# A fused attention, convolution and expert kernel: the replication product between two weighings, one bias row added to x on GpSimd, x's products behind the z products

## The chip, the cores and the metric

The kernel runs on the 8 cores of one Trainium2 chip. Each core works on one image of the batch and shares nothing with the others. The time is device time in microseconds (us) of the slowest core.

## The reference

Each image has 16x16 tokens of 96 channels in f32. The program is one transformer-like block:

```python
x = x + conv(ln_c(x), ...)        # bi-level attention, then two depthwise 3x3 convolutions
t = t + ffn(ln_t(t), ...)         # 4 experts of 384 hidden units, the best 2 of 4 by gate
# inside conv, per image:
xc  = 4x4 means of x;  attn = softmax(q k^T * scale) over 16 windows; xo = attn @ v
idx = top 4 windows;   yo = softmax(Q Kg^T * scale) @ Vg       # 8 heads of 12, fine attention
xn  = dwconv3x3(repeat(xo, 4x4), dwx_w, dwx_b)                 # the coarse map, spread out
z   = 0.5 * xn + 0.5 * yo
z   = dwconv3x3(z, dw_w, dw_b);  z = pw_w z + pw_b
```

## The kernel before

The tokens are held as two chunks of 128. All instructions are put in their engine's order by hand, and semaphores tie the engines together. TensorE (PE) runs its list in that order: a product whose operand is late holds back all that stand behind it. In places where it would wait, filler products (`keep_warm`, 512 columns of bf16 ones) are written into the list.

The part that the change touches goes as follows. The names are those of the code, and L numbers are those of the profile.

- **Scores.** Four pairs of heads t = 0 to 3. `scores_a(t)` (L714) makes the scores in one layout, VectorE (DVE) takes their row maxima (L501, one instruction for a pair), `lower(t, 0)` and `lower(t, 1)` (L725) subtract the maxima, and `scores_b(t)` (L738, with `lower(t, 1)` as its first part) makes them in the layout that is used. `scores_b` begins with a wait until `lower(t, 0)` has finished (`half_lowered`). ScalarE (ACT) then takes the exponentials (L357): heads 0 to 5 whole, heads 6 and 7 by chunks, in the order 6 and 7 of chunk 0, 6 and 7 of chunk 1.
- **Coarse path.** The coarse attention's output `xo` (L770) is scaled on ACT (L377), laid out by heads on GpSimd (POOL, L306, `xo_diag`), and replicated by PE for the nine taps (L792 and L793, into bank 0, which head 0's scores held before). DVE multiplies the result by the tap weights (L512, L514).
- **Weighing.** `weigh(g, c)` (L747) multiplies the probabilities of the four heads of group g, chunk c, by the values: 8 passes, each on a 32-column part of the array. The sums of group 0 go to SBUF on DVE (L519), those of group 1 on ACT (L386). `by_token(g)` (L755) turns them, and DVE divides by the denominators (L523, L525, `fine`).
- **The map z.** Its bank gets `bias` of `up_a` and of `upb_sb` (L805, four products) and last the turned `fine` (L816). ACT copies chunk 0 to `z_mid` (L390), DVE chunk 1 (L531).
- **Convolution with the pointwise product.** The nine taps of both chunks are shared out: five go to PE with weights multiplied in beforehand (`PE_TAPS`, L833), the others are summed on DVE (L543, L546) and ACT (L396) into `z_acc`, which `pointwise` (L838) multiplies. Taps with j = 0 read `z_left`, a shifted copy that ACT makes (L400). The same banks 6 and 7 (`CONV`) also get x itself (L813, identity times `x_mid`), and the row of the depthwise bias through the pointwise weights (L822). `x_mid` is complete early (POOL, L293 and L294).
- **After it** ACT loads the table of the GELU (L403), squares the result (L406), POOL takes the root (L317), DVE normalises (L554), and the expert layer follows, PE after PE product (L864 to L876).

POOL has, behind `xo_diag`, the splitting of the experts' weights `w1` (L312, L314), which is used at the start of the expert layer.

Of the kernel before, what the change touches and what calls it, by code (L numbers as in the profile page):

```python
# [7 lines left out]
ALU = mybir.AluOpType  # L8
ACT = mybir.ActivationFunctionType
# [4 lines left out]
P = 128  # L14
# [35 lines left out]
PE_TAPS = [4, 1, 3, 6, 0]  # L50
PE_STEPS = [(1, 4), (0, 1), (1, 1), (0, 4), (0, 3), (0, 6), (0, 0), (1, 6), (0, None), (1, 3), (1, 0), (1, None)]
DVE_STEPS = [(0, 7), (0, 5), (0, 2), (1, 5), (0, 8), (1, 8), (1, 2)]
ACT_STEP = (1, 7)


WARM_START, WARM_RSTD, WARM_TURN, WARM_HEAD, WARM_MAP, WARM_NORM, WARM_NORM_LAST, WARM_ROUND = 9, 1, 1, 1, 1, 5, 2, 1
TAPS_A = P // NWIN
# [22 lines left out]
def metaformer_image(nc, x, ind, choose, upc, upb, qk, wv_from, small, w1, w2, b2, out):  # L80
    ctx = ExitStack()
    with ctx:
        def sb(name, shape, dt=F32):
            return ctx.enter_context(nc.sbuf_tensor(name, shape, dt))

        def sem(name):
            return ctx.enter_context(nc.semaphore(name))
# [69 lines left out]
        xs2 = sb("xs2", [P, CHUNKS, C])  # L157
        x_mid = sb("x_mid", [P, CHUNKS, COLS])

# [21 lines left out]
        def bank(i):  # L181
            return ps[:, i, :]
# [5 lines left out]
        VC_AT, SC_AT = TOK, 2 * NWIN  # L188
        CONV, ZMAP = (6, 7), (2, 3)
        XT2, GATE, UP = (0, 1), 6, (2, 3, 4, 5)  # L190

# [26 lines left out]
        pv_psum, pv_copied_first, pv_copied, pvT_psum, den_done, fine_done = [sem(n) for n in ("pv_psum", "pv_copied_first", "pv_copied", "pvT_psum", "den_done", "fine_done")]  # L218
        z_psum, z_done, z_shifted, pw_psum = [sem(n) for n in ("z_psum", "z_done", "z_shifted", "pw_psum")]
        pw_mean_done, pw_centred, x_centred = [sem(n) for n in ("pw_mean_done", "pw_centred", "x_centred")]  # L220
        conv_step = [sem(f"conv_step_{c}") for c in range(CHUNKS)]
# [45 lines left out]
        def _(pool):  # L267
# [33 lines left out]
            for n, k in enumerate(PE_TAPS):  # L301
# [21 lines left out]
        def _(act):  # L323
# [35 lines left out]
            def exps(h):  # L359
# [17 lines left out]
            nc.scalar.activation(xo_own[:, :, :].rearrange("p h d -> p (h d)"), bank(COARSE)[:, 0:C], ACT.Identity,  # L377
                                 scale=ec_rec[:, 0:1]).then_inc(xo_scaled, 1)
            for h in range(HEADS - 2):
                exps(h)  # L380
# [8 lines left out]
            act.wait_ge(z_zero, 2)  # L389
            nc.scalar.activation(z_mid[:, 1:1 + CROWS, :], bank(ZMAP[0])[0:C, 0:P].rearrange("c (i j) -> c i j", j=SIDE), ACT.Copy).then_inc(z_done, 1)  # L390

            c, k = ACT_STEP
            first = z_mid[:, k // 3 + CROWS * c:k // 3 + CROWS * c + CROWS, :]
            act.wait_ge(small_in, 16)
            act.wait_ge(z_done, CHUNKS)
            nc.scalar.activation(z_acc[:, CROWS * c:CROWS * c + CROWS, :], first, ACT.Identity,  # L396
                                 scale=small_sb[0:C, S_DW + k:S_DW + k + 1]).then_inc(conv_step[c], 1)

            act.wait_ge(z_done, CHUNKS)
            nc.scalar.activation(z_left[:, 1:1 + SIDE, 1:SIDE], z_mid[:, 1:1 + SIDE, 0:SIDE - 1], ACT.Copy).then_inc(z_shifted, 1)  # L400
# [19 lines left out]
        def _(dve):  # L420
# [95 lines left out]


            dve.wait_ge(pv_psum, 1)
            nc.vector.tensor_copy(pv_sb[:, 0, :], bank(PV[0])[:, 0:TOK]).then_inc(pv_copied_first, 1)  # L519
            for g in range(2):  # L520
# [9 lines left out]
            dve.wait_ge(z_zero, 2)  # L530
            nc.vector.tensor_copy(z_mid[:, 1 + CROWS:1 + SIDE, :], bank(ZMAP[1])[0:C, 0:P].rearrange("c (i j) -> c i j", j=SIDE)).then_inc(z_done, 1)  # L531

            dve.wait_ge(z_done, CHUNKS)
            dve.wait_ge(small_in, 16)
# [95 lines left out]
        def _(pe):  # L630
# [101 lines left out]
            def scores_b(t):  # L732
                pe.wait_ge(half_lowered, 2 * t + 2)
                lower(t, 1)
                for c in range(CHUNKS):
                    for h in (2 * t, 2 * t + 1):
                        rows, _ = head_rows(h)
                        ins = nc.tensor.matmul(bank(SCORES[h])[:, TOK * c:TOK * c + TOK], kq_st[rows, t, 0, P * c:P * c + P],  # L738
                                               kq_st[rows, t, 1, :], start=False, stop=True, skip_group_check=True)
                        if c == CHUNKS - 1:  # L740
                            ins.then_inc(b_psum, 1)
# [10 lines left out]
            def by_token(g):  # L752
                pe.wait_ge((pv_copied_first, pv_copied)[g], 1)
                for c in range(CHUNKS):
# [14 lines left out]
            pe.wait_ge(vc_done, 1)  # L769
            nc.tensor.matmul(bank(COARSE)[:, 0:C], ecT[:, :], vc[:, :], start=True, stop=True).then_inc(xo_psum, 1)  # L770
            pe.wait_ge(neg_ready, 1)
            pe.wait_ge(a_max, 2)
# [6 lines left out]
            pe.wait_ge(xo_scaled, 1)  # L779
            pe.wait_ge(v_ready, 1)  # L780
            scores_a(3)
# [4 lines left out]
            pe.wait_ge(a_max, HEADS)  # L786
            lower(3, 0)
            pe.wait_ge(xo_done, 1)
            pe.wait_ge(upc_in, 16)
# [4 lines left out]
                             start=True, stop=True).then_inc(rep_psum, 1)  # L794
            scores_b(3)
            weigh(0, 0)
            weigh(0, 1)
            weigh(1, 0)
# [10 lines left out]
            bias(upb_sb[:, B_W:B_W + C], upb_sb[:, B_A:B_A + TOK], False)  # L809
            pe.wait_ge(x_centred, CHUNKS)  # L810
            pe.wait_ge(x_columns, 2)
            for c in range(CHUNKS):
                nc.tensor.matmul(bank(CONV[c])[:, 0:COLS], ident[:, :], x_mid[:, c, :], start=True, stop=False)  # L813
            pe.wait_ge(fine_done, 2)
            for c in range(CHUNKS):
                nc.tensor.matmul(bank(ZMAP[c])[0:C, 0:P], fine[:, c, :, :].rearrange("p h d -> p (h d)"), ident[:, :],  # L816
                                 start=False, stop=True, skip_group_check=True).then_inc(z_psum, 1)
            pe.wait_ge(small_in, 16)
            pe.wait_ge(pw_centred, 1)
            pe.wait_ge(pw_column, 1)  # L820
            for c in range(CHUNKS):
                nc.tensor.matmul(bank(CONV[c])[:, 0:COLS], small_sb[:, S_DWB:S_DWB + P], pw_mid[:, :], start=False, stop=False)  # L822
            keep_warm(WARM_MAP, WARM_LATER)

            pe.wait_ge(z_done, CHUNKS)
            pe.wait_ge(taps_ready, len(PE_TAPS))

            def convolve(c, k):
                i, j = TAPS[k]
                if j == 0:  # L830
                    pe.wait_ge(z_shifted, 1)
                src = (z_left if j == 0 else z_mid)[:, i + CROWS * c:i + CROWS * c + CROWS, :]
                nc.tensor.matmul(bank(CONV[c])[:, 0:COLS], src.rearrange("c i j -> c (i j)"), tap_w[:, PE_TAPS.index(k), :], start=False, stop=False)  # L833
# [6 lines left out]

            for c, k in PE_STEPS:
                if k is None:
                    pointwise(c)
                else:
                    convolve(c, k)
# [157 lines left out]
```

## Time and profile before

| what | us |
|---|---|
| runs, one execution each | 49.99, 50.06, 41.73 |
| profiled execution | 41.7 |
| span of its slowest core (6), first to last instruction | 40.0 |
| spans of the other cores | 39.6 to 39.9 |
| mean granted TensorE clock of the cores | 0.991 to 1.000 |
| PE busy in that span | 36.6 (91%) |
| DVE, ACT, POOL busy | 25.1, 20.9, 18.7 |

Of the profiled time, 1.7 us lie around the span. The profile page gives busy time by engine, the chain of work that ended last and the costliest groups; the timeline gives instructions in order of time, where neighbours of one kind are merged. An f32 product is made in two passes, and each pass is one instruction of the trace: L816's two products are four rows. "PEld" is the load of the weights, which overlaps the pass before it. The start of a row is exact; the end of a PE row is modelled.

### The profile page before, as it was taken

To read this page: it belongs to the slowest core of one execution; us is meant where nothing else is said; L and a number is where in the kernel's file an instruction comes from. 1 tells how busy PE (TensorE), PEld (TensorE's weight loads), DVE (VectorE), ACT (ScalarE), POOL (GpSimd) and SP (SyncE) were. 2 spreads that over 40 slices of the span, in tenths; PEclk is the share of its full clock that TensorE was granted. 3 is DMA by queue.
4 is the path that set the end of the run, shared out by engine and by line. 5 is a ranking of instruction groups with operands and counts; after the bars stand their busy time and mean duration, and the time that the engine had idled before them with its cause. 6 is when DMAs were issued, how large, how long until landed. Compare 5 with 4: busy or idle time off the path is not lost.

```text
span 40.0 us, 894 instructions; the slowest of 8 cores (39.6 to 40.0 us)
## 1 busy us (share of the span) xinstructions
PE 36.6 (91%) x305; PEld 29.1 (73%) x305; DVE 25.1 (63%) x98; ACT 20.9 (52%) x55; POOL 18.7 (47%) x37
## 2 busy tenths in 40 slices
PE   1999999999998999999999999999999999999600
PEld 1333379997775997764499899647999999999400
DVE  0868686488959999640362795187501789996600
ACT  0297026378977099949220699434683454343000
POOL 3996770694899549999970000740088000000000
PEclk9999999999999999999999999999999999999999
DMA  0160696968998730000000000000000000000021
GB/s 0 28 161 0 142 80 193 272 168 275 286 169 197 235 122 17 8 0 0 0 0 0 0 0 8 0 0 0 16 0 0 0 0 0 0 0 0 0 62 37
DMA packets 1828, 2.47 MB, mean 62 GB/s; under 512 B 720, under 2 KB 1584, under 8 KB 1824
## 3 DMA queue, kind: packets, MB, share of 16 engines
q1 hardware_dynamic: 1616, 2.34, 26.0%
q10 hardware_dynamic: 208, 0.09, 0.8%
q8 instruction: 2, 0.03, 0.3%
q14 instruction: 2, 0.02, 0.1%
HBM read 2.33 MB, written 0.10 MB: 61 GB/s over the span
## 4 chain that ended last, share of the span: by engine, by line
PE 92%; DVE 1%; issue 1%
PE ps L637 16%; PE ps L876 13%; PE ps L725 7%; PE ps L833 6%; PE ps L747 5%; PE ps L864 4%; PE ps L665 4%; PE ps L714 4%; PE ps L865 4%; PE ps L867 4%; PE ps L672 3%; PE ps L738 3%; PE ps L805 2%; PE ps L755 1%; PE ps L650 1%; PE ps L674 1%
## 5 line engine op out<-in xcount | busy, mean ns | idle before, releaser
L637 PE MATMUL ps<-const-bfloat16-1.0 128*128 128x512 bf16 (+1 forms) x20 | 7.2, 496 | 0.8 <-PEq L989 0.8
L876 PE MATMUL ps<-w_sb,hid 128*128 128x96 f32 x48 | 6.6, 269 | 0.0
L417 ACT ACTIVATE hid<-ps 128x256 f32<-128x256 f32 x12 | 4.5, 384 | 3.7 <-PE ps L867 3.7
L876 PEld LDWEIGHTS ps<-w_sb,hid 128*128 128x128 f32 x48 | 6.1, 191 | 0.0
L357 ACT ACTIVATE probs<-ps 128x512 f32<-128x512 f32 (+1 forms) x10 | 4.5, 513 | 1.5 <-PE ps L738 1.5
L637 PEld LDWEIGHTS ps<-const-bfloat16-1.0 128*128 128x128 bf16 x20 | 2.5, 128 | 3.5 <-issue 2.7
L501 DVE TENSOR_REDUCE row_max<-ps 128x4 fp32r<-128x1024 f32 x4 | 4.6, 1216 | 0.4 <-PE ps L714 0.4
L864 PE MATMUL ps<-t_hi,w_hi 97*128 97x256 f32 x12 | 4.2, 353 | 0.0
L314 POOL TENSOR_TENSOR w_lo<-w_sb,w_hi 97x384 fp32r<-97x384 f32 x4 | 4.0, 1006 | 0.3
L725 PE MATMUL ps<-neg_ident,row_max 64*128 64x128 f32 x32 | 3.4, 289 | 0.2
L865 PE MATMUL ps<-t_hi,w_lo 97*128 97x256 f32 x12 | 3.3, 281 | 0.0
L317 POOL TENSOR_TENSOR rstd<-var_eps,half_power 128x1 f32<-128x1 f32 x2 | 1.1, 565 | 4.5 <-ACT squares L406 4.4
L867 PE MATMUL ps<-t_lo,w_hi 97*128 97x256 f32 x12 | 3.2, 279 | 0.0
L725 PEld LDWEIGHTS ps<-neg_ident,row_max 64*128 64x128 f32 x32 | 2.4, 184 | 0.9 <-issue 0.4
L320 POOL TENSOR_TENSOR g_exp<-euler,g_in 128x8 f32<-128x8 f32 x1 | 1.7, 1654 | 2.7 <-DVE g_in L587 2.7
L302 POOL TENSOR_SCALAR tap_w<-pw_mid,small_sb 96x98 f32<-96x98 f32 x5 | 2.6, 538 | 0.1
L615 DVE SCALAR_TENSOR_TENSOR acc<-ps,mix,acc 128x96 f32<-128x96 f32 x8 | 2.2, 311 | 0.8 <-PE ps L876 0.6
L312 POOL CAST w_hi<-w_sb 97x384 fp32r<-97x384 f32 x4 | 2.0, 507 | 1.0 <-DMA w_sb<-in_w 1.0
L352 ACT ACTIVATE kq_st<-ps 128x512 fp32r<-128x512 f32 x4 | 2.2, 598 | 0.4 <-PE ps L674 0.4
L864 PEld LDWEIGHTS ps<-t_hi,w_hi 97*128 97x128 f32 x12 | 2.3, 191 | 0.1
L865 PEld LDWEIGHTS ps<-t_hi,w_lo 97*128 97x128 f32 x12 | 2.3, 190 | 0.0
L867 PEld LDWEIGHTS ps<-t_lo,w_hi 97*128 97x128 f32 x12 | 2.2, 188 | 0.0
(163 smaller groups left out, 81.0 us busy)
## 6 DMA issues: line engine op xcount, KB each, us to landing
w_sb<-in_w SPq DMA_DIRECT2D x1, 672.0 KB, 8.7
w_sb<-in_w SPq DMA_DIRECT2D x1, 576.0 KB, 9.4
upc_sb<-in_upc SPq DMA_DIRECT2D x1, 248.0 KB, 3.9
b_sb<-in_b SPq DMA_DIRECT2D x1, 192.0 KB, 9.5
choose_b<-in_choose SPq DMA_DIRECT2D x1, 112.0 KB, 3.4
ind_b<-in_ind SPq DMA_DIRECT2D x1, 104.0 KB, 1.9
small_sb<-in_small SPq DMA_DIRECT2D x1, 103.7 KB, 3.2
out<-acc SPq DMA_DIRECT2D x2, 48.0 KB, 1.5
```

Of the source, the lines that this page charges most:

```text
L302: nc.gpsimd.tensor_scalar(tap_w[:, n, :], pw_mid[0:C, :], small_sb[0:C, S_DW + k:S_DW + k + 1], None, ALU.mult).then_inc(taps_ready, 1)
L314: nc.gpsimd.tensor_tensor(w1_lo[:, some, :], w1_sb[:, some, :], w1_hi[:, some, :].bitcast(F32), ALU.subtract).then_inc(w1_parts, 1)
L357: nc.scalar.activation(probs[:, h, some, :], scores[:, some, :], ACT.Exp, scale=SCALE).then_inc(exp_done, 1)
L417: nc.scalar.activation(hid[:, n, :], bank(UP[n % len(UP)])[:, 0:TOK], ACT.Gelu).then_inc(hid_done, 1)
L501: nc.vector.tensor_reduce(row_max[:, h:h + heads, :].rearrange("p h c -> p (h c)"), some, AX.X, ALU.max).then_inc(a_max, heads)
L637: nc.tensor.matmul(bank(k)[:, 0:blocks * P], ones(P), ones(blocks * P), start=True, stop=True)
L725: ins = nc.tensor.matmul(dst[:, :, P * c + at:P * c + at + HALF], row_max[at:at + HALF, h, c:c + 1].to_broadcast([HALF, P]), neg_ident[at: ...
L833: nc.tensor.matmul(bank(CONV[c])[:, 0:COLS], src.rearrange("c i j -> c (i j)"), tap_w[:, PE_TAPS.index(k), :], start=False, stop=False)
L864: nc.tensor.matmul(dst, w1_hi[:, n, :], t2_hi[:, :], start=True, stop=False)
L865: nc.tensor.matmul(dst, w1_lo[:, n, :], t2_hi[:, :], start=False, stop=False)
L867: nc.tensor.matmul(dst, w1_hi[:, n, :], t2_lo[:, :], start=False, stop=True).then_inc(up_psum, 1)
L876: ins = nc.tensor.matmul(bank(Y[e][c])[:, C * c:C * c + C], hid[:, n, P * c:P * c + P], w2_sb[:, n, :], start=(j == 0 and (c == 0 or Y[e][ ...
```

## The change

The replication products (L792, L793) move from in front of `scores_b(3)` to a place behind `weigh(0, 0)` and `weigh(0, 1)`, ahead of `weigh(1, 0)`. On DVE the copy of the first group's sums moves ahead of the two multiplications by tap weights. The depthwise bias row is now made once, by one product behind L770 into a free part of bank 7 (`row_psum`), copied to SBUF by ACT behind L377 (`row_copied`) and added to `x_mid` for both chunks by POOL behind `xo_diag` (`x_row`, 128 x 196 elements). The third pair's `scores_a` waits for the copy. The products of x stand behind the z products and read `x_row`; the two bias products and the one filler product ahead of the convolution are gone. The first two taps wait for chunk 0 of the map alone, the next two for chunk 1, the fifth for the shifted copy; the order of the taps is changed to suit.

```diff
-PE_STEPS = [(1, 4), (0, 1), (1, 1), (0, 4), (0, 3), (0, 6), (0, 0), (1, 6), (0, None), (1, 3), (1, 0), (1, None)]
+PE_STEPS = [(0, 4), (0, 1), (1, 4), (1, 1), (0, 3), (0, 0), (0, 6), (1, 6), (0, None), (1, 3), (1, 0), (1, None)]
+ALONE, SHIFTED = 2, 4
...
 (POOL, behind xo_diag and ahead of w1's parts)
+            pool.wait_ge(x_centred, CHUNKS)
+            pool.wait_ge(x_columns, 2)
+            pool.wait_ge(row_copied, 1)
+            nc.gpsimd.tensor_tensor(x_row[:, :, :], x_mid[:, :, :], dwb_row[:, :].unsqueeze(1).to_broadcast([P, CHUNKS, COLS]),
+                                    ALU.add).then_inc(x_ready, 1)
...
 (ACT, behind xo_own and ahead of the exponentials)
+            act.wait_ge(row_psum, 1)
+            nc.scalar.activation(dwb_row[:, :], bank(VPROJ)[:, ROW_AT:ROW_AT + COLS], ACT.Copy).then_inc(row_copied, 1)
...
 (DVE, behind the memsets)
+            dve.wait_ge(pv_psum, 1)
+            nc.vector.tensor_copy(pv_sb[:, 0, :], bank(PV[0])[:, 0:TOK]).then_inc(pv_copied_first, 1)
             dve.wait_ge(rep_psum, 1)
             ... up_a, upb_sb ...
-            dve.wait_ge(pv_psum, 1)
-            nc.vector.tensor_copy(pv_sb[:, 0, :], bank(PV[0])[:, 0:TOK]).then_inc(pv_copied_first, 1)
...
 (PE, behind xo_psum)
+            pe.wait_ge(small_in, 16)
+            pe.wait_ge(pw_centred, 1)
+            pe.wait_ge(pw_column, 1)
+            pe.wait_ge(v_ready, 1)
+            nc.tensor.matmul(bank(VPROJ)[:, ROW_AT:ROW_AT + COLS], small_sb[:, S_DWB:S_DWB + P], pw_mid[:, :], start=True,
+                             stop=True).then_inc(row_psum, 1)
...
             pe.wait_ge(xo_scaled, 1)
-            pe.wait_ge(v_ready, 1)
+            pe.wait_ge(row_copied, 1)
             scores_a(3)
...
             lower(3, 0)
+            scores_b(3)
+            weigh(0, 0)
+            weigh(0, 1)
             pe.wait_ge(xo_done, 1)
             ... the two replication products ...
-            scores_b(3)
-            weigh(0, 0)
-            weigh(0, 1)
             weigh(1, 0)
             weigh(1, 1)
...
-            pe.wait_ge(x_centred, CHUNKS)
-            pe.wait_ge(x_columns, 2)
-            for c in range(CHUNKS):
-                nc.tensor.matmul(bank(CONV[c])[:, 0:COLS], ident[:, :], x_mid[:, c, :], start=True, stop=False)
             pe.wait_ge(fine_done, 2)
             ... the z products ...
-            for c in range(CHUNKS):
-                nc.tensor.matmul(bank(CONV[c])[:, 0:COLS], small_sb[:, S_DWB:S_DWB + P], pw_mid[:, :], start=False, stop=False)
-            keep_warm(WARM_MAP, WARM_LATER)
-
-            pe.wait_ge(z_done, CHUNKS)
+            pe.wait_ge(x_ready, 1)
+            for c in range(CHUNKS):
+                nc.tensor.matmul(bank(CONV[c])[:, 0:COLS], ident[:, :], x_row[:, c, :], start=True, stop=False)
+
             pe.wait_ge(taps_ready, len(PE_TAPS))
...
-            for c, k in PE_STEPS:
+            pe.wait_ge(z_done[0], 1)
+            for n, (c, k) in enumerate(PE_STEPS):
+                if n == ALONE:
+                    pe.wait_ge(z_done[1], 1)
+                if n == SHIFTED:
+                    pe.wait_ge(z_shifted, 1)
```

## Rows read from the trace of the kernel before

**Rows 1.** The page: busy tenths of PE and granted clock, 40 slices of 1 us.
```profile
PE   1999999999998999999999999999999999999600
PEclk9999999999999999999999999999999999999999
```

**Rows 2.** The chain that ended last: start us, us, what.
```profile
0.83 4.21 PE ps L637 x10
...
12.63 0.14 issue
...
22.08 0.42 PE ps L822 x4
22.50 0.22 PE ps L637
```

**Rows 3.** Timeline of PE, 13 to 20 us: start us, us, engine, line, tiles, shape, count.
```profile
13.01 0.48 PE L714 MATMUL ps<-kq_st 64*128 64x256 f32 x4
...
14.93 0.96 PE L725 MATMUL ps<-neg_ident,row_max 64*128 64x128 f32 x8
...
15.46 0.44 PE L725 MATMUL ps<-neg_ident,row_max 64*128 64x128 f32 x4
...
16.07 0.44 PE L725 MATMUL ps<-neg_ident,row_max 64*128 64x128 f32 x4
16.43 0.46 PE L792 MATMUL ps<-xo_diag,upc_sb 128*128 128x96 f32 x2
...
17.09 0.44 PE L725 MATMUL ps<-neg_ident,row_max 64*128 64x128 f32 x4
...
17.75 2.01 PE L747 MATMUL ps<-probs,v_aug 128*32 128x256 f32 x32
...
18.64 0.90 PE L747 MATMUL ps<-probs,v_aug 128*32 128x256 f32 x12
...
19.69 0.44 PE L755 MATMUL ps<-ident_sb,pv_sb 128*128 128x128 f32 x2
```

**Rows 4.** Timeline of DVE, 11 to 22 us.
```profile
11.39 4.62 DVE L501 TENSOR_REDUCE row_max<-ps 128x4 fp32r<-128x1024 f32 x4 [0.41 <-PE ps L714]
...
17.38 0.23 DVE L514 TENSOR_TENSOR upb_sb<-ps,upb_sb 16x96 f32<-16x96 f32 x1
...
21.06 0.26 DVE L525 TENSOR_TENSOR fine<-ps,den_rec 128x96 f32<-128x96 f32 x1
```

**Rows 5.** Timeline of ACT, 17 to 21 us.
```profile
17.86 1.21 ACT L357 ACTIVATE probs<-ps 128x256 f32<-128x256 f32 x4 [0.55 <-PE ps L738]
...
19.83 0.38 ACT L386 ACTIVATE pv_sb<-ps 128x256 f32<-128x256 f32 x1 [0.76 <-PE ps L747]
```

**Rows 6.** Timeline of ACT and POOL around 13 us.
```profile
12.73 0.34 ACT L377 ACTIVATE xo_own<-ps,ec_rec 128x96 f32<-128x96 f32 x1 [0.28 <-PE ps L770]
...
13.20 0.35 POOL L306 TENSOR_TENSOR xo_diag<-xo_own,ind_b 128x96 f32<-128x96 f32 x1
...
14.58 0.51 POOL L312 CAST w_hi<-w_sb 97x384 fp32r<-97x384 f32 x1 [1.03 <-DMA w_sb<-in_w]
15.17 1.00 POOL L314 TENSOR_TENSOR w_lo<-w_sb,w_hi 97x384 fp32r<-97x384 f32 x1
```

**Rows 7.** Timeline of all engines, 21 to 25 us.
```profile
21.40 0.47 PEld L816 LDWEIGHTS ps<-ident_sb,fine 128*96 128x96 f32 x4
...
22.12 0.29 DVE L531 COPY z_mid<-ps 96x128 f32<-96x128 f32 x1 [0.80 <-PE ps L816]
...
22.56 1.03 PE L833 MATMUL ps<-tap_w,z_mid 96*128 96x98 f32 x8
...
22.81 0.39 ACT L400 ACTIVATE z_left<-z_mid 96x240 f32<-96x240 f32 x1
23.21 1.28 ACT L403 ACT_TABLE_LOAD   x1
...
24.75 0.25 ACT L406 ACTIVATE squares<-ps 128x97 f32<-128x97 f32 x1
```

More of the change, by code:

```diff
@@ L50 @@
 PE_TAPS = [4, 1, 3, 6, 0]
-PE_STEPS = [(1, 4), (0, 1), (1, 1), (0, 4), (0, 3), (0, 6), (0, 0), (1, 6), (0, None), (1, 3), (1, 0), (1, None)]
+PE_STEPS = [(0, 4), (0, 1), (1, 4), (1, 1), (0, 3), (0, 0), (0, 6), (1, 6), (0, None), (1, 3), (1, 0), (1, None)]
+ALONE, SHIFTED = 2, 4
 DVE_STEPS = [(0, 7), (0, 5), (0, 2), (1, 5), (0, 8), (1, 8), (1, 2)]
 ACT_STEP = (1, 7)
-WARM_START, WARM_RSTD, WARM_TURN, WARM_HEAD, WARM_MAP, WARM_NORM, WARM_NORM_LAST, WARM_ROUND = 9, 1, 1, 1, 1, 5, 2, 1
+WARM_START, WARM_RSTD, WARM_TURN, WARM_HEAD, WARM_NORM, WARM_NORM_LAST, WARM_ROUND = 9, 1, 1, 1, 5, 2, 1
 TAPS_A = P // NWIN
@@ L157, in metaformer_image @@
         xs2 = sb("xs2", [P, CHUNKS, C])
-        x_mid = sb("x_mid", [P, CHUNKS, COLS])
+        x_mid, x_row = sb("x_mid", [P, CHUNKS, COLS]), sb("x_row", [P, CHUNKS, COLS])
+        dwb_row = sb("dwb_row", [P, COLS])
         squares = sb("squares", [P, CHUNKS, C + 1])
@@ L189, in metaformer_image @@
         CONV, ZMAP = (6, 7), (2, 3)
+        ROW_AT = VC_AT + C
         XT2, GATE, UP = (0, 1), 6, (2, 3, 4, 5)
@@ L218, in metaformer_image @@
         pv_psum, pv_copied_first, pv_copied, pvT_psum, den_done, fine_done = [sem(n) for n in ("pv_psum", "pv_copied_first", "pv_copied", "pvT_psum", "den_done", "fine_done")]
-        z_psum, z_done, z_shifted, pw_psum = [sem(n) for n in ("z_psum", "z_done", "z_shifted", "pw_psum")]
-        pw_mean_done, pw_centred, x_centred = [sem(n) for n in ("pw_mean_done", "pw_centred", "x_centred")]
+        z_psum, z_shifted, pw_psum = [sem(n) for n in ("z_psum", "z_shifted", "pw_psum")]
+        z_done = [sem(f"z_done_{c}") for c in range(CHUNKS)]
+        pw_mean_done, pw_centred, x_centred, row_psum, row_copied, x_ready = [
+            sem(n) for n in ("pw_mean_done", "pw_centred", "x_centred", "row_psum", "row_copied", "x_ready")]
         conv_step = [sem(f"conv_step_{c}") for c in range(CHUNKS)]
@@ L389, in _ @@
             act.wait_ge(z_zero, 2)
-            nc.scalar.activation(z_mid[:, 1:1 + CROWS, :], bank(ZMAP[0])[0:C, 0:P].rearrange("c (i j) -> c i j", j=SIDE), ACT.Copy).then_inc(z_done, 1)
+            nc.scalar.activation(z_mid[:, 1:1 + CROWS, :], bank(ZMAP[0])[0:C, 0:P].rearrange("c (i j) -> c i j", j=SIDE), ACT.Copy).then_inc(z_done[0], 1)
             c, k = ACT_STEP
@@ L394, in _ @@
             act.wait_ge(small_in, 16)
-            act.wait_ge(z_done, CHUNKS)
+            act.wait_ge(z_done[0], 1)
+            act.wait_ge(z_done[1], 1)
             nc.scalar.activation(z_acc[:, CROWS * c:CROWS * c + CROWS, :], first, ACT.Identity,
                                  scale=small_sb[0:C, S_DW + k:S_DW + k + 1]).then_inc(conv_step[c], 1)
-            act.wait_ge(z_done, CHUNKS)
             nc.scalar.activation(z_left[:, 1:1 + SIDE, 1:SIDE], z_mid[:, 1:1 + SIDE, 0:SIDE - 1], ACT.Copy).then_inc(z_shifted, 1)
@@ L530, in _ @@
             dve.wait_ge(z_zero, 2)
-            nc.vector.tensor_copy(z_mid[:, 1 + CROWS:1 + SIDE, :], bank(ZMAP[1])[0:C, 0:P].rearrange("c (i j) -> c i j", j=SIDE)).then_inc(z_done, 1)
-            dve.wait_ge(z_done, CHUNKS)
+            nc.vector.tensor_copy(z_mid[:, 1 + CROWS:1 + SIDE, :], bank(ZMAP[1])[0:C, 0:P].rearrange("c (i j) -> c i j", j=SIDE)).then_inc(z_done[1], 1)
+            dve.wait_ge(z_done[0], 1)
+            dve.wait_ge(z_done[1], 1)
             dve.wait_ge(small_in, 16)
@@ L817, in _ @@
                                  start=False, stop=True, skip_group_check=True).then_inc(z_psum, 1)
-            pe.wait_ge(small_in, 16)
-            pe.wait_ge(pw_centred, 1)
-            pe.wait_ge(pw_column, 1)
+            pe.wait_ge(x_ready, 1)
             for c in range(CHUNKS):
-                nc.tensor.matmul(bank(CONV[c])[:, 0:COLS], small_sb[:, S_DWB:S_DWB + P], pw_mid[:, :], start=False, stop=False)
-            keep_warm(WARM_MAP, WARM_LATER)
-            pe.wait_ge(z_done, CHUNKS)
+                nc.tensor.matmul(bank(CONV[c])[:, 0:COLS], ident[:, :], x_row[:, c, :], start=True, stop=False)
             pe.wait_ge(taps_ready, len(PE_TAPS))
@@ L829, in convolve @@
                 i, j = TAPS[k]
-                if j == 0:
-                    pe.wait_ge(z_shifted, 1)
                 src = (z_left if j == 0 else z_mid)[:, i + CROWS * c:i + CROWS * c + CROWS, :]
```

## The prediction

> **What bounds the kernel now.** I began with the page's two rows of tenths [rows 1]: PE is busy for 8 or 9 tenths of every slice from the second to the thirty-seventh, at a granted clock of 9 tenths or more throughout. That alone says little, because fillers are busy time too. The chain that ended last [rows 2] is nearly all PE, and one of its pieces, 0.22 us just ahead of the convolution, is a filler; where a filler stands, PE had a wait to cover, and something else set the pace. So I asked at each place that the change touches what the next product really waited for, in the timelines.
>
> There are four such places, and the pace passes from engine to engine:
>
> 1. Up to 16.0 us DVE sets it. The four maxima run back to back, 4.62 us from 11.39 [rows 4], so the last ends at 16.01, and `lower(3, 0)` starts at 16.07 [rows 3].
> 2. From 16.07 to 19.69 it is PE's own list: four intervals between starts [rows 3]. 16.07 to 17.09 is `lower(3, 0)` with the replication, 1.02. 17.09 to 17.75 is the rest of `scores_b(3)`, 0.66. 17.75 to 18.64 is the weighing of group 0, 0.89. 18.64 to 19.69 is group 1, 1.05. The exponentials end at 17.86 + 1.21 = 19.07 [rows 5]. A weigh is two sets of passes, 0.22 each (0.89 / 4), so `weigh(1, 1)` could have started at 18.64 + 0.44 = 19.08; its first set started at 19.16, which is the end of the row of three sets at 18.64 (19.54) less one set's length. That length is the weigh row's end, 17.75 + 2.01 = 19.76, less its last start of 19.38 (19.16 + 0.22). PE stood 0.08 to 0.10 for ACT, no more.
> 3. From 19.69 to the map, PE and the two copying engines meet almost exactly. ACT's copy of group 1 ends at 20.21 [rows 5], `fine` at 21.06 + 0.26 = 21.32 [rows 4], and the weights of the z product load at 21.40 [rows 7].
> 4. In the convolution DVE's copy of the map ends at 22.41 and the first tap starts at 22.56. ACT then makes `z_left`, to 23.20, loads its table to 24.49, and squares chunk 0 at 24.75, the row without an idle time, so nothing outside ACT held it [rows 7].
>
> **The replication.** Before, it stands in a place where PE has something to wait for. `scores_b` starts with a wait for PE's own `lower`. Where nothing is between them, as in pair 2, the starts of `lower(2, 0)` and `lower(2, 1)` are 15.46 - 14.93 = 0.53 apart; in pair 3, with the replication between, 1.02 [rows 3]. So taking it out gains 0.49 there, though its own stretch is 17.09 - 16.43 = 0.66. The exponentials of heads 6 and 7 start as much earlier: 17.86 less 0.49 is 17.37, and ACT is free at 17.31 (the row's 0.55 of idle) [rows 5]. They would end at 18.58.
>
> Behind the weighing of group 0 it costs its stretch again. The trace doesn't show it there; the nearest row is that stretch, 0.66. A lower bound is four bare passes, 0.42, as L822's four take in the chain [rows 2]. An upper one is 0.66 and 0.07 more for leaving the weighing's 32-column pattern: the last set of weighing started at 19.38 and the next full product at 19.69, 0.31, where sets follow each other at 0.22, and part of that, 0.02, is rounding. I take 0.66, since it holds the same two products with the same change of shape between them.
>
> PE's sum from 16.07 to `by_token(0)` is then 0.53 + 0.66 + 0.89 + 0.66 + 0.95 = 3.69, where 0.95 is 1.05 without the stand of 0.10, as the exponentials end at 18.58 and `weigh(1, 1)` comes at 16.07 + 0.53 + 0.66 + 0.89 + 0.66 + 0.44 = 19.25. Before it was 19.69 - 16.07 = 3.62. So the move gives +0.07, with ends of -0.17 and +0.14. ACT gains half a microsecond and PE can't use it: it is now 0.6 late for exponentials that are done.
>
> The rows show that a change of the array's shape is not free: the full product after the weighing comes about 0.3 after the last set, against 0.22 within. The Trainium skill (TensorEngine Tiling (Array Packing), Tiling Modes, Key Properties) says that a change of tiling mode drains the engine. Counted by it, the old order has five changes between L738 of pair 2 and `by_token(0)`, the new one four, since L793 and the weighing behind it share the 32-column mode; at 0.07 each the sum would be 0.00 where the rows give +0.07.
>
> **DVE beside it.** Its copy of group 0 now stands ahead of the two multiplications, and it waits for a product that is done 0.6 before the replication, so it delays nothing. Replication ends near 18.15 + 0.66 = 18.81 by starts; the two multiplications ended 17.61 - 17.09 = 0.52 after that point before [rows 3, 4], so they end at 19.33, ahead of the first bias product, which follows `by_token(0)` at 19.76. If that cover went, the bias product would wait, one for one.
>
> **The bias row.** The new product costs half of L822's four passes, 0.21 [rows 2], at a place where PE has 0.14 of idle in the chain before `lower(0, 0)` [rows 2]; so between 0 and 0.07 of it shows, plus up to 0.07 if the shape change counts. Queued behind it are `lower(0, 0)` and `scores_a(2)`. The latter ends at 13.49, and DVE's third maximum starts at 11.39 + 2 x 1.155 = 13.70 [rows 3, 4]; from PE's end to DVE's start about 0.14 passes (that leaves 0.07 of cover). So the maxima slip by 0 to 0.07; I take 0.03. Whether it slips less than nothing I exclude, as nothing is taken away there.
>
> The copy on ACT follows L377, which ends at 13.07, and costs about the same, 0.34: 13.41 [rows 6]. `scores_a(3)` waits for it, but stands behind `scores_b(0)`, whose products come after 13.49 [rows 3], so it is covered; the first exponentials come later still. POOL's addition has 196 elements a partition. The nearest rows are 96 elements in 0.35 and 384 in 1.00 [rows 6], which gives about 0.57 by the line between them. It starts at 13.55 and ends at 14.12, in the 1.03 that POOL waits for the experts' weights until 14.58. Without that cover the splitting of `w1` would slip by 0.57, and it is not needed before the expert layer. Cost: nothing. Its bounds are 0.35 and 1.00, and even the latter ends at 14.55.
>
> **The products around the map.** Before, x's products filled the time in which DVE made `fine`. Now PE stands there: `fine` ends at 21.32, the next load can follow 0.05 later, as a load follows DVE's copy of the map at 22.41 (first tap at 22.56, 0.10 after its load). So the z products start at 21.47 against 21.50 or so before. That is nothing, and the map moves by what came before it.
>
> Behind them go 0.42 of x's products where 0.42 of the old bias and 0.22 of filler were [rows 2]. PE can take the first tap at about 22.34 in place of 22.56, since chunk 0 of the map is enough. But the fifth tap waits for `z_left`, which ends at 23.20 and depends on DVE's copy as before. The four taps ahead of it take 8 passes, 0.87, so they ended at 22.56 + 0.87 = 23.43 before; now the fifth can start at 23.20 + 0.15 = 23.35. The 0.22 shrink to 0.08. And even these reach the end only if squares of chunk 0 could start earlier, while ACT comes to them straight from `z_left` and its table [rows 7]. I count 0, with 0.08 as the other end.
>
> **The sum.** +0.07 (replication) + 0.03 (row) + 0 (map) + 0 (convolution) = +0.10. The ends are -0.17 - 0.08 = -0.25 and +0.14 + 0.14 = +0.28. The profiled execution took 41.7, 40.0 of it the span; 41.8 is my time. Of the three runs shown one, at 41.73, agrees with the profiled one; the median, 49.99, belongs to two runs that do not, and my number is for executions like the profiled one, whose rows it is made from. A difference of under 2%, 0.83 us, can't be told from none with this kernel.
>
> **Rivals.**
>
> - *The replication vanishes in the wait for the exponentials.* Then `weigh(1, 1)` is set by ACT, at 18.58 + 0.09 = 18.67 in place of 19.16: -0.49, with the convolution's 0.08 -0.57, so 41.1. For it: the exponentials do come that much earlier. Against it: PE has no such wait left; by starts it is at 18.15 with the weighing of group 0 done, and would have to replicate in 0.08 to meet it. Chance 0.06.
> - *The replication costs its bare passes.* -0.17 and some of the 0.08: 41.45. For it: one change of shape less, and the 0.66 were measured around two changes. Chance 0.17.
> - *The early row decides.* The new product and its two changes of shape hold `lower(0, 0)` for 0.2 and more, the third maximum slips with it, and everything after DVE's maxima too. It decides from 0.07 of delay on, one for one. With the replication at its upper end: +0.14 + 0.3, so 42.1. For it: the cover is 0.07 only. Chance 0.10.
> - *The clock.* The filler and two bias products go, and PE stands for `fine`, for the map and for `z_left`. If it falls to the lower of its two levels there, each of the convolution's 24 passes, 0.105 [rows 2], takes twice as long: +2.5, so 44.2. The price shows in the fillers: 4.21 for ten at the start, 0.22 for one later [rows 2]. It decides from 0.83 / 0.105, 8 passes at the lower level. Against it: the new stands are 0.3, 0.1 and 0.1 long in a stretch that is otherwise full, and the clock stays up in the page's last slices, where PE is at 6 tenths and then at none [rows 1]. Chance 0.04. Of this the Trainium skill (TensorE: Matmul & The Clock Gate, Part 4: PE-mode transpose) says that transposes don't count as busy in the same way; there are four passes of them behind the weighings, which no row here tells from others.
> - *The change doesn't do what it says*, as the wait for `z_left` undoes the split of the taps: that is my forecast for this part.
>
> **How the numbers follow.** The forecast, 41.6 to 42.0, has 0.61, the rivals 0.06, 0.17, 0.10 and 0.04, and 0.02 stay for a cover that I misread. Only the clock passes 2% upwards for sure, and some 0.01 of the early row; nothing that I can work out passes it downwards, but the 0.02 I put there. The range has to take in 41.45 with a run's scatter and the early row: 41.2 to 42.2 leaves out the clock and half of the first rival.
>
> **What would show it.** In the changed kernel: `lower(3, 0)` to `lower(3, 1)` at 0.53; exponentials of heads 6 and 7 without idle ahead of them and ending near 18.6; the replication between 18.15 and 18.81; no PEld wait on ACT's probabilities; `by_token(0)` 3.69 after `lower(3, 0)`; z's load waiting for `fine`; the fifth tap waiting for `z_left`; squares of chunk 0 straight behind the table load. I would be wrong if the replication were much shorter there, if `lower(0, 0)` came over 0.15 later after the first maximum, or if fillers elsewhere, 5 before the first transposition, stretched.

## The result: 0.17 us later where every core's clock rises, and a median of 46.18

Against the kernel before, the changed kernel takes 1.0042 of the time (95% interval 1.0025 to 1.0059): 41.89 to 41.99 us in place of 41.73 to 41.89. The median of its 8 executions is 46.18 and that of the kernel before, in as many, 41.83, because in four and in three of them at least one core took 48 us or more; in the one of these that was traced, TensorE stayed at 1.2 GHz up to 27 us. Such executions are left out of the ratio.

The profiled execution is one with such a core, core 6. I read the change on core 5, whose TensorE ran at the higher level from 6.3 us on and whose span, 40.4, is the longest of the other seven. First its PE, 12 to 20.5 us; the columns are those of [rows 3], which it answers.

```profile
12.46 0.46 PE L783 MATMUL ps<-vc,ecT 16*128 16x96 f32 x2
12.84 0.46 PE L788 MATMUL ps<-pw_mid,small_sb 97*128 97x98 f32 x2
13.24 0.44 PE L738 MATMUL ps<-neg_ident,row_max 64*128 64x128 f32 x4
...
16.51 0.96 PE L738 MATMUL ps<-neg_ident,row_max 64*128 64x128 f32 x8
17.31 0.45 PE L751 MATMUL ps<-kq_st 64*128 64x256 f32 x4
17.70 1.07 PE L760 MATMUL ps<-probs,v_aug 128*32 128x256 f32 x16
18.70 0.46 PE L814 MATMUL ps<-xo_diag,upc_sb 128*128 128x96 f32 x2
19.09 0.26 PE L815 MATMUL ps<-xo_diag,upc_sb 128*16 128x96 f32 x1
19.10 0.42 PE L760 MATMUL ps<-probs,v_aug 128*32 128x256 f32 x3
19.18 0.25 PE L815 MATMUL ps<-xo_diag,upc_sb 128*16 128x96 f32 x1
19.26 1.03 PE L760 MATMUL ps<-probs,v_aug 128*32 128x256 f32 x13
20.22 0.44 PE L768 MATMUL ps<-ident_sb,pv_sb 128*128 128x128 f32 x2
```

The bias row's product (L788) pushes `lower(0, 0)` (now L738) to 0.78 after the product of the coarse path. From `lower(3, 0)` to `by_token(0)` it is 20.22 - 16.51 = 3.71, where 3.69 was forecast. The last replication product (L815, 16 columns wide) and the first passes of the weighing behind it take turns in the rows from 19.09 to 19.26. The four maxima and the exponentials on DVE and ACT, and POOL's addition, answer [rows 4 to 6]:

```profile
11.67 4.79 DVE L513 TENSOR_REDUCE row_max<-ps 128x4 fp32r<-128x1024 f32 x4 [0.43 <-PE ps L727]
...
13.34 0.25 ACT L390 ACTIVATE dwb_row<-ps 128x98 f32<-128x98 f32 x1
...
13.77 0.57 POOL L316 TENSOR_TENSOR x_row<-x_mid,dwb_row 128x196 f32<-128x196 f32 x1
...
14.52 4.50 ACT L367 ACTIVATE probs<-ps 128x512 f32<-128x512 f32 x10 [0.92 <-PE ps L751]
14.53 0.50 POOL L322 CAST w_hi<-w_sb 97x384 fp32r<-97x384 f32 x1 [0.19 <-DMA w_sb<-in_w]
```

The maxima take 4.79 in place of 4.62 [rows 4]. ACT has no idle among its ten exponentials, which end at 19.02, 1.20 before `by_token(0)` at 20.22 in the fence above; before, it was 19.69 - 19.07 = 0.62 [rows 3, 5]. The lead is there and unused. POOL's addition took 0.57 and ended at 14.34, ahead of the weights' landing. The part around the map, same core, answers [rows 7]:

```profile
21.90 0.46 PEld L831 LDWEIGHTS ps<-ident_sb,fine 128*96 128x96 f32 x4 [0.37 <-DVE fine L537]
...
22.62 0.29 DVE L543 COPY z_mid<-ps 96x128 f32<-96x128 f32 x1 [0.77 <-PE ps L831]
...
22.84 1.08 PE L842 MATMUL ps<-tap_w,z_mid 96*128 96x98 f32 x8
...
23.34 0.39 ACT L412 ACTIVATE z_left<-z_mid 96x240 f32<-96x240 f32 x1
23.74 1.28 ACT L415 ACT_TABLE_LOAD   x1
23.77 0.97 PEld L842 LDWEIGHTS ps<-tap_w,z_left 96*128 96x128 f32 x8
...
25.04 0.20 ACT L415 ACTIVATE table<-const-float32-1.0 128x1 f32<-128x1 f32 x1
25.17 0.25 ACT L418 ACTIVATE squares<-ps 128x97 f32<-128x97 f32 x1
```

The first tap starts 0.22 after DVE's copy starts (0.44 in [rows 7]), the fifth tap's load stands directly behind the shifted copy, and the squares come 1.44 after that copy's end where it was 1.55.

Since cores start their first maximum at different times (10.97 to 11.39 before), I measure from that start. Over cores whose clock rose, each distance repeats to 0.01 or 0.02:

| kernel | first maximum to `by_token(0)` | to squares of chunk 0 | sum |
|---|---|---|---|
| before | 8.29 | 5.06 | 13.35 |
| changed | 8.55 | 4.94 | 13.49 |

So the change costs 0.26 up to `by_token(0)` and gives back 0.12 behind it, 0.14 in all. From the squares to the end of DVE's last sum in the expert layer it is 13.24 to 13.26 before and 13.29 to 13.30 after, 0.04 more. That part comes with the bias row: e2_row below, which has the row alone, shows 13.29 to 13.30 as well, while e1_replication and e3_taps stay at 13.23 to 13.26. The GELUs start 0.81 apart in place of 0.80; why stays open. With it the rows give 0.14 + 0.04 = 0.18, where the ratio gives 0.17.

### The profile page after: what moved, and what is told of

It is laid out like the page before. It is cut to its first block, busy times and chain, and to the rows that moved or that the text cites. A ratio compares the mean times of both kernels' runs of the same rounds, so it can differ in the third digit from the quotient of the medians.

```text
span 48.7 us, 890 instructions; the slowest of 8 cores (39.7 to 48.7 us)
## 1 busy us (share of the span) xinstructions
PE 45.1 (93%) x301; PEld 36.1 (74%) x302; DVE 25.5 (52%) x98; ACT 21.2 (43%) x56; POOL 19.1 (39%) x38
## 3 DMA queue, kind: packets, MB, share of 16 engines
q1 hardware_dynamic: 1616, 2.34, 20.5%
## 4 chain that ended last, share of the span: by engine, by line
PE 92%; DVE 2%; issue 1%
PE ps L650 13%; PE ps L890 11%; PE ps L738 8%; PE ps L678 6%; PE ps L760 6%; PE ps L727 5%; PE ps L842 5%; PE ps L685 5%; PE ps L751 4%; PE ps L878 4%; PE ps L881 3%; PE ps L879 3%; PE ps L687 2%; PE ps L715 2%; PE ps L831 1%; PE ps L788 1%
## 5 line engine op out<-in xcount | busy, mean ns | idle before, releaser
L650 PE MATMUL ps<-const-bfloat16-1.0 128*128 128x512 bf16 (+1 forms) x18 | 6.6, 507 | 0.9 <-PEq L1003 0.8
L738 PE MATMUL ps<-neg_ident,row_max 64*128 64x128 f32 x32 | 4.7, 390 | 0.2
L738 PEld LDWEIGHTS ps<-neg_ident,row_max 64*128 64x128 f32 x32 | 4.2, 320 | 0.7 <-PE ps L738 0.6
L760 PE MATMUL ps<-probs,v_aug 128*32 128x256 f32 x32 | 3.1, 508 | 0.0
L727 PE MATMUL ps<-kq_st 64*128 64x256 f32 x16 | 3.1, 481 | 0.0
L685 PE MATMUL ps<-kq_part,chooser 112*128 112x256 f32 x8 | 3.0, 494 | 0.0
L751 PE MATMUL ps<-kq_st 64*128 64x256 f32 x16 | 2.9, 465 | 0.0
```

The lines of the kernel that those rows point to most:

```text
L650: nc.tensor.matmul(bank(k)[:, 0:blocks * P], ones(P), ones(blocks * P), start=True, stop=True)
L685: ins = nc.tensor.matmul(bank(STACK[t])[:, TOK * n:TOK * n + TOK], chooser[:, 2 * i + n, :], kq_part[:, g, n, :], start=(n == 0), stop=(n ...
L738: ins = nc.tensor.matmul(dst[:, :, P * c + at:P * c + at + HALF], row_max[at:at + HALF, h, c:c + 1].to_broadcast([HALF, P]), neg_ident[at: ...
L760: ins = nc.tensor.matmul(bank(PV[g])[VCOL * k:VCOL * k + VCOL, 0:TOK], v_aug[:, c, 4 * g + k, :], probs[:, 4 * g + k, c, :], start=(c == 0 ...
```

## The experiments

Two theories stood. A, read from the rows above: the early bias row costs 0.16 or 0.17 by delaying the third maximum, the replication 0.09, and the taps give back 0.11. B: the sizes of the prediction, or one part as the whole. Of e1, e2 and e3 each has one part alone, and e5 leaves one part out. The two numbers given for a run are the distances of the table, first maximum to `by_token(0)` and `by_token(0)` to the squares.

**e1_replication**: the kernel before with the replication behind `weigh(0, 1)` and DVE's copy ahead.


> The kernel before with the replication alone moved behind group 0's weighing, and DVE's copy ahead of its two multiplications. Theory A, by the new trace (L738 to L768 is 3.71 us where L725 to L755 was 3.62): +0.09 us, ratio 1.002. Theory B, that the move is the whole of the slowdown: +0.17, ratio 1.004. Theory C, that the exponentials' lead is used: below 0.995. In all, heads 6 and 7 should be exponentiated 0.5 us earlier.


Measured: 1.0023 (0.9989 to 1.0057); 8.38 and 5.06 on all eight cores. From core 0:
```profile
11.08 4.61 DVE L501 TENSOR_REDUCE row_max<-ps 128x4 fp32r<-128x1024 f32 x4 [0.41 <-PE ps L714]
...
13.71 4.54 ACT L357 ACTIVATE probs<-ps 128x512 f32<-128x512 f32 x10 [0.94 <-PE ps L738]
...
17.94 0.46 PE L795 MATMUL ps<-xo_diag,upc_sb 128*128 128x96 f32 x2
...
19.46 0.44 PE L755 MATMUL ps<-ident_sb,pv_sb 128*128 128x128 f32 x2
```
The replication alone costs 0.09. The ratio's interval holds both 1 and theory B's 1.004; the rows decide. ACT is done at 18.25, and `by_token(0)` comes at 19.46: theory C has its lead and no use for it.

**e2_row**: the kernel before with the row alone.
```diff
+ (PE, behind xo_psum)    matmul(bank(VPROJ)[:, ROW_AT:...], small_sb[:, S_DWB:...], pw_mid)
+ (ACT, POOL)             dwb_row, x_row = x_mid + dwb_row
- (PE, behind z products) the two bias products
```


> The kernel before with the bias row alone: one product behind L770, the copy on ACT, the addition on POOL; x's products stay ahead of the z products, the filler stays, the two bias products go. Theory A: lower(0, 0) comes 0.18 later after L770, the four maxima take 4.78 in place of 4.62, and the end is 0.16 late, ratio 1.004. Theory B, the prediction's size: +0.03, ratio 1.001. If the product's delay were caught by a cover, the maxima would stay at 4.62.


Measured: 1.0052 (1.0030 to 1.0073); 8.46 and 5.06. Core 0:
```profile
11.22 4.78 DVE L511 TENSOR_REDUCE row_max<-ps 128x4 fp32r<-128x1024 f32 x4 [0.42 <-PE ps L724]
...
12.00 0.46 PE L780 MATMUL ps<-vc,ecT 16*128 16x96 f32 x2
12.39 0.46 PE L785 MATMUL ps<-pw_mid,small_sb 97*128 97x98 f32 x2
12.78 0.44 PE L735 MATMUL ps<-neg_ident,row_max 64*128 64x128 f32 x4
```
The row costs 8.46 - 8.29 = 0.17 by itself up to `by_token(0)`, since the delay of `lower(0, 0)` isn't caught ahead of the third maximum, and 0.04 in the expert layer; the ratio's 0.22 holds both. Taking 0.42 us of bias products from behind the map gives nothing as long as the taps keep their wait: the second distance is 5.06 in both kernels.

**e3_taps**: the kernel before without the filler, with the new order and split waits.
```diff
-            keep_warm(WARM_MAP, WARM_LATER)
-            pe.wait_ge(z_done, CHUNKS)
+            pe.wait_ge(z_done[0], 1)   # chunk 1 at the third tap, z_shifted at the fifth
```


> The kernel before with only the filler gone and the taps in the new order with their waits split; both x and bias products stay where they are. Theory A, by the new trace (by_token(0) to the squares of chunk 0 is 4.95 where it was 5.06): -0.11 us, ratio 0.997, and the fifth tap waits for the shifted copy. Theory B, the prediction's: squares of chunk 0 are held by ACT's table load, so 0, ratio 1.000.


Measured: 0.9995 (0.9973 to 1.0017); 8.29 and 4.97. The rows show 0.09 gained, theory A's in kind; the ratio can't tell it from none.

**e5_no_replication**: the changed kernel with the replication back in its old place.


> The changed kernel with the replication back in front of scores_b(3) and DVE's copy behind the multiplications. Theory A: +0.16 (row) - 0.11 (taps) = +0.05 against the kernel before, ratio 1.001. Theory B, that the move is the whole: 1.000 or less. Theory C, that row and move share a cost: as slow as the changed kernel, 1.004.


Measured: all six executions, 50.27 to 51.84, had a core at the lower clock level, and the ratio of 1.2043 (1.2019 to 1.2067) speaks of that and not of the edit. On the other seven cores of the profiled one it is 8.46 and 4.94, theory A: 13.35 + 0.17 - 0.12 = 13.40. With e1 and e2 the parts add up: 0.09 + 0.17 + (4.94 - 5.06) = 0.14, as measured.

**e8_row_in_wait**: the changed kernel with the row's product between `lower(2, 0)` and `lower(2, 1)`, its copy on DVE behind the maxima and POOL's addition behind the split weights.
```diff
             lower(2, 0)
+            ... matmul(bank(REPLICA)[:, ROW_AT:...], small_sb[:, S_DWB:...], pw_mid) ...
             scores_b(2)
```


> The changed kernel with the bias row's product moved into the wait between lower(2, 0) and lower(2, 1), its copy on DVE behind the maxima and the addition on POOL behind the split weights. Theory A, the early product costs by its place (it delays the third maximum): the maxima take 4.62 again and lower(3, 0) comes 0 to 0.1 late, so 0.07 to 0.17 less than the changed kernel, ratio to the kernel before 1.000 to 1.002. Theory B, a full-shape product between two half-shape ones costs the same anywhere, 0.17: ratio 1.004. Left out of neither: all outputs are computed.


Measured: median 50.37 of six, one of them with no low clock, at 42.16, too few for a ratio; 8.47 and 4.95 on six cores. Core 0:
```profile
14.54 0.44 PE L738 MATMUL ps<-neg_ident,row_max 64*128 64x128 f32 x4
14.91 0.46 PE L802 MATMUL ps<-pw_mid,small_sb 97*128 97x98 f32 x2
15.30 0.44 PE L738 MATMUL ps<-neg_ident,row_max 64*128 64x128 f32 x4
```
The two `lower`s are 0.76 apart where they were 0.53, so PE's wait for itself hides 0.16 of the 0.39 that the product takes there. The maxima are back at 4.62, and the row costs 8.47 - 8.38 = 0.09 in place of 0.17. Place counts for about half of it; theory B's "the same anywhere" fell, and so did the hope for nothing.

**e6_left_first** and **e7_table_early** follow the part that gained. Both are e3_taps with ACT's shifted copy ahead of its tap; e7 also has the dummy GELU, which loads the table, behind the copy of group 1's sums.


> e3_taps (the kernel before with no filler and the split taps) with ACT's two steps behind the map swapped: the shifted copy first, its tap second. The fifth tap then has its operand 0.4 us earlier and PE has no wait there. Theory A: ACT's table load holds the squares of chunk 0 as soon as PE is ahead, since it still stands behind both steps; they start 4.97 us after by_token(0) as in e3_taps, ratio 0.999. Theory B: PE and DVE set them, 4.75 to 4.85, ratio 0.996.

> e6_left_first with the GELU table loaded in ACT's wait ahead of the map (behind the copy of group 1's sums), where it stands 1.7 us. Theory A, ACT held the squares: they start near 4.80 after by_token(0), bounded by DVE's steps, -0.25 us against the kernel before, ratio 0.994. Theory B, the table load is not on the path: same as e6_left_first. If the table had to be loaded again behind the copies, the squares would come later than 5.06.


Measured, each ratio from only two executions with no low clock: e6 0.9949 (0.9907 to 0.9991), 8.29 and 4.95; e7 0.9943 (0.9909 to 0.9977), 8.29 and 4.91. So e6 stayed near its theory A, 4.97, and far from 4.75 to 4.85. ACT in e7, core 6:
```profile
19.89 0.38 ACT L388 ACTIVATE pv_sb<-ps 128x256 f32<-128x256 f32 x1 [0.76 <-PE ps L749]
20.30 1.28 ACT L389 ACT_TABLE_LOAD   x1
21.59 0.20 ACT L389 ACTIVATE table<-const-float32-1.0 128x1 f32<-128x1 f32 x1
21.97 0.27 ACT L393 ACTIVATE z_mid<-ps 96x128 f32<-96x128 f32 x1 [0.17 <-PE ps L818]
22.59 0.40 ACT L400 ACTIVATE z_left<-z_mid 96x240 f32<-96x240 f32 x1 [0.35 <-DVE z_mid L532]
22.90 0.39 ACT L401 ACTIVATE z_acc<-z_mid,small_sb 96x128 f32<-96x128 f32 x1
24.67 0.25 ACT L407 ACTIVATE squares<-ps 128x97 f32<-128x97 f32 x1 [1.38 <-PE ps L836]
```
The table load fits into ACT's old stand and is not repeated. ACT now stands 1.38 for PE, and the squares are still only 0.04 earlier than in e6: ACT and PE were level, as one is moved away the other holds. The expected 4.80 wasn't reached. At the end e7 has nothing over e6: from the squares to DVE's last sum it is 13.24 or 13.25 in e7 and 13.20 or 13.21 in e6, whose squares of chunk 1 follow those of chunk 0 after 0.63 in place of 0.67. Both end 0.15 earlier than the kernel before, by the rows.

**e10_dve_order**: e7_table_early with all of DVE's steps of chunk 0 first.


> e7_table_early with DVE's steps of chunk 0 all ahead of those of chunk 1. In e7_table_early the pointwise product of chunk 0 loads right behind DVE's fifth step. Theory A, that step held it: it comes up to 0.3 earlier, bounded by PE's taps, so the squares start near 4.82 after by_token(0), 0.24 less than the kernel before, ratio 0.993 to 0.995. Theory B, PE's own list held it: 4.91 as in e7_table_early.


Measured: 4.89, 0.02 of the 0.09 expected, so DVE's fifth step was hardly what held PE. The new order also delays chunk 1: its squares come 0.89 after those of chunk 0 in place of 0.67, and the last sum 13.46 to 13.49 after them in place of 13.24, so e10 ends 0.2 later than e7 and is no gain over the kernel before. Of its seven executions three had no low clock (41.87 to 42.02), beside one of the kernel before (41.76): no ratio.

**The clock at the start.** What put the median at 46.18 was still open. In the changed kernel's profiled execution, core 6 (first fence) and core 5 (second):
```profile
0.83 4.21 PE L650 MATMUL ps<-const-bfloat16-1.0 128*128 128x512 bf16 x10 [0.83 <-PEq L1003]
...
6.04 0.49 PE L692 MATMUL ps<-pooled,wts 96*96 96x16 f32 x2
6.37 0.48 PE L693 MATMUL ps<-pooled,wts 96*96 96x16 f32 x2
6.69 0.75 PE L678 MATMUL ps<-t_hi,w_hi 96*112 96x256 f32 x2
...
26.67 0.74 PE L814 MATMUL ps<-xo_diag,upc_sb 128*128 128x96 f32 x2
```
```profile
6.04 0.49 PE L692 MATMUL ps<-pooled,wts 96*96 96x16 f32 x2
6.37 0.34 PE L693 MATMUL ps<-pooled,wts 96*96 96x16 f32 x2
6.56 0.47 PE L678 MATMUL ps<-t_hi,w_hi 96*112 96x256 f32 x2
```
Up to 6.3 us the two cores agree. Then one rises, while the other makes the same products at half the rate up to 27 us. The page's granted clock for core 6 is 1.000 all the same; the length of the products tells what it doesn't. Such cores come in the kernel before as well: in 35 of its 71 executions, taking those beside the changed kernel and beside the experiments together. So I changed only the number of fillers at the start (`WARM_START`, 9; the first row of a fence also counts the half-length filler that stands behind them).

> The kernel before with 12 filler products in place of 9 at the start. In the profiled execution of the changed kernel one core's fillers, and everything up to 27 us, ran at the lower of TensorE's two levels. Theory A, the rise depends on the filled start: with three more every core runs at the higher level from the middle of the first 10 us, at a cost of 0 to 1.2 us because PE reaches its first product late, ratio 1.00 to 1.03. Theory B, it doesn't depend on it: some core still stays at the lower level in part of the executions, the cost is the same.

> The kernel before with 10 filler products at the start in place of 9. One filler is 0.42 us at the lower level, so the cost is at most 0.42 where PE is late on the slowest core, ratio up to 1.010. Theory A, the rise depends on how long the start is filled without a gap: cores that stay at the lower level become rarer, but don't vanish. Theory B, any product more does it: none of them is left. Theory C: no change, 4 in 10 executions.

> The kernel before with 8 filler products at the start. Theory A, the length of the start's fill decides whether TensorE's clock rises: more cores stay at the lower level than with 9, in nearly every execution, and the median lies near 50 or above. Theory B, the rise has nothing to do with it and ten was luck: as many as in the kernel before that runs beside it.

> e10_dve_order with 12 filler products at the start. If the longer fill makes TensorE's clock rise on every core, as it did in all six executions of e9_more_fill, all executions lie at 42.4 to 42.6 (42.7 less 0.2 to 0.3), and their median is below that of the kernel before wherever that has cores that stay at the lower level. If e9_more_fill was chance, some lie near 50.

> The changed kernel with 10 filler products at the start in place of 9. If the tenth filler is what keeps the clock from staying low, and the change has no part in it, all executions lie at 42.12 (e12_fill_ten) + 0.17 = 42.3. If the change (a filler gone, PE standing for the map) brings it about, some lie near 50.

> e7_table_early with 10 filler products at the start. e7_table_early started the squares 0.15 earlier than the kernel before, ratio 0.994 there; with 0.35 for the filler (42.12 against 41.76) all executions should lie at 41.9 to 42.0. Rival: that cores at the lower level come back, since a filler ahead of the convolution is gone here too.

| kernel | fillers at the start | executions with a core at the low level | times of the others | ratio (interval) |
|---|---|---|---|---|
| e15_fill_eight | 8 | 6 of 6 | none | 1.1935 (1.1879 to 1.1990), low against not low |
| before | 9 | 35 of 71 | 41.69 to 42.06 | 1 |
| changed | 9 | 4 of 8 | 41.89 to 41.99 | 1.0042 (1.0025 to 1.0059) |
| e12_fill_ten | 10 | 0 of 5 | 41.92 to 42.15 | - |
| e13_changed_fill_ten | 10 | 1 of 6 (47.7) | 42.25 to 42.37 | 1.0120 (1.0084 to 1.0156) |
| e14_best_fill_ten | 10 | 0 of 12 | 41.81 to 42.14 | 1.0043 (1.0021 to 1.0066) |
| e9_more_fill | 12 | 0 of 6 | 42.56 to 42.75 | 1.0181 (1.0156 to 1.0205) |
| e11_order_and_fill | 12 | 0 of 5 | 42.49 to 42.77 | - |

The start's fill decides it: every execution with 8, about half with 9, one of 23 with 10, none of 11 with 12. The tenth filler costs some 0.35 (the median of 42.12 against 41.76, the one execution beside it with no low clock), three cost 0.76 (0.0181 of 41.9). On core 3 of e15's profiled execution (span 48.2) the products behind the fillers keep their double length, on core 5 of e12's (40.4) they lose it at 6.46:
```profile
0.83 3.87 PE L637 MATMUL ps<-const-bfloat16-1.0 128*128 128x512 bf16 x9 [0.83 <-PEq L989]
...
5.98 0.49 PE L679 MATMUL ps<-pooled,wts 96*96 96x16 f32 x2
```
```profile
0.83 4.64 PE L637 MATMUL ps<-const-bfloat16-1.0 128*128 128x512 bf16 x11 [0.83 <-PEq L989]
...
6.46 0.34 PE L679 MATMUL ps<-pooled,wts 96*96 96x16 f32 x2
```
The changed kernel has its share like the one before (4 of 8 beside 3 of 8), and the same cure, so the change isn't needed to bring it about. Whether it makes it more frequent stays open: e5 had 6 of 6 beside 7 of 24 of the kernel before, e8 5 of 6 beside 6 of 11, and the kernel before alone went from 7 of 24 to 10 of 11 between sets of runs. One of six in e13 shows that ten fillers don't exclude it. e14_best_fill_ten is the version I would ship: the median of its 12 executions is 41.98, where that of the 17 of the kernel before beside it is 49.93, though where no core stays low it is 0.4% slower. Its median and ten of the twelve lie in the expected 41.9 to 42.0 (the others at 41.81 and 42.14). e11, with a median of 42.75, came out above its 42.4 to 42.6 and no earlier than e9's 42.72, as the order of e10 loses behind the squares what it gained ahead of them.

## Why the prediction was wrong, point by point

- **The number's reach** is the step that failed, with the clock's term in it. It said "my number is for executions like the profiled one". For those, 41.8 was forecast and 41.89 to 41.99 came. But the range of 41.2 to 42.2 was given for the time, and two of the three runs shown lay at 50: the same start was in the changed kernel, and the median of 8 fell between the two groups. Nothing in the argument asked why the runs differed by 8 us. The rival on the clock looked at the stands around the map alone, at +2.5 and a chance of 0.04. The clock didn't fall there (on core 5 the first eight tap passes took 1.08, beside 1.03 before); it failed to rise behind the start's fill, and that cost about 8. The trace of one core at 1.2 GHz and e9, e12 and e15 show it.
- **The replication** was right in mechanism and in its sum: +0.07 forecast, 0.09 measured alone (e1). PE's own list set the pace, ACT's half microsecond went unused. Its terms were off by 0.1 each way: leaving the weighing cost 0.11 that was not in the sum, and the replication with the weighing behind it took 20.22 - 18.70 = 1.52 where 0.66 + 0.95 = 1.61 was counted. That they cancelled is luck. One reading was off as well: `weigh(1, 1)` began at 19.12 in the trace before, not at 19.16, so it stood 0.05 for the exponentials.
- **The early row** was mis-sized: 0.03 was taken, with 0.14 as the far end, and it cost 0.17 (e2). From the coarse product to `lower(0, 0)` it is 12.84 - 12.46 = 0.38 and 13.24 - 12.84 = 0.40 now. The trace before has 12.77 - 12.17 = 0.60 from one to the other, core 6:

```profile
12.17 0.46 PE L770 MATMUL ps<-vc,ecT 16*128 16x96 f32 x2
12.77 0.44 PE L725 MATMUL ps<-neg_ident,row_max 64*128 64x128 f32 x4
```

If the coarse product took 0.38 there too, 0.22 of that was idle, so the idle was even longer than the 0.14 of the chain. The price was what was wrong: the product takes 0.40 with its changes of shape and not 0.21, and 0.18 of it shows. And the cover of 0.07 ahead of the third maximum wasn't there: 0.18 went in and 0.17 came out. Its own sign of being wrong, `lower(0, 0)` over 0.15 later after the first maximum, came up: 13.24 - 11.67 = 1.57 where it was 12.77 - 11.39 = 1.38. The rival "the early row decides" is what happened, at about half its price.

- **DVE and POOL** went as forecast: 0.57 for the addition, ahead of the weights' landing; the multiplications ahead of their use.
- **The map and the convolution** were counted at 0, with 0.08 as the other end, and gave 0.12: 0.09 by the taps (e3) and 0.03 when x's or the bias's products are also gone from PE's list (e5). "While ACT comes to them straight from `z_left` and its table" was wrong. Beside [rows 7], the trace before has:

```profile
24.32 0.39 PE L838 MATMUL ps<-pw_mid,z_acc 96*128 96x98 f32 x2
...
24.51 0.20 ACT L403 ACTIVATE table<-const-float32-1.0 128x1 f32<-128x1 f32 x1
```

The pointwise product ended at 24.71, within 0.04 of the squares at 24.75. ACT alone could have started them 0.1 earlier: they came 24.75 - 24.51 = 0.24 after the dummy GELU's start, where the changed kernel has 25.17 - 25.04 = 0.13. An idle time of zero on an engine that has just finished doesn't say which of two had the last word. e6 and e7 show both at once.

- **The sum** came to +0.10 and the rows show +0.14 up to the squares, as errors of 0.14 and -0.12 nearly cancelled, which is luck. The 0.04 in the expert layer was no term of it.
- **The drain rule**, that a change of tiling mode drains the engine (the Trainium skill, TensorEngine Tiling (Array Packing), Tiling Modes, Key Properties), agrees with the trace where a full-shape product stands between 16-row and 64-row ones: two passes of 0.105 take 0.39 there (e8 and e2). Counted in changes at 0.07 each it would have made the replication's move free, where it cost 0.09. Leaving the weighing alone costs 0.11: 18.70 - 17.70 = 1.00 to the replication, against 0.89 to the next weighing in [rows 3].

## What to carry to other kernels

When repeated executions of one kernel fall into two groups, the first question is what separates them, before any edit is costed: here one more filler at the start was worth 8 us in half of the executions, and the edit 0.17. Work moved to an earlier place on the engine that feeds a chain of back-to-back steps costs its length with its changes of shape (0.40 here for 0.21 of passes), less only the idle that it meets there. An engine that gets its operands 0.5 us sooner gains nothing if the next one works through its own list.

## What the runs showed of the hardware

By the length of its products in the changed kernel's trace, TensorE's first stretch at 1.2 GHz ended at 6.4 us (core 5), or, in a core that looks the same up to 6.3 (core 6), at 27.3, between the first replication product (0.74) and the second (0.26), with no filler near. On core 6 PE had been 96 to 100% busy in every 5 us from 5 to 25 us. The granted clock in the rows was 1.000 on that core throughout; a filler of 512 columns took 0.42 in the start and 0.22 later [rows 2]. A two-pass f32 product of 98 columns between two row-tiled ones took 0.39 (e2, e8), where two such passes back to back take 0.21 [rows 2]. With the product of 16 columns' width in front of a weighing in 32-column parts, the passes of both take turns, and the weighing starts 0.01 after it (19.09 and 19.10 in the first fence).
